# State-space loop: VectorE's product with C stands between the two scans of a step

## The chip, the cores and the metric

## The reference, cut to what matters

The program is four stages on 8192 tokens of width 256: a gated linear recurrence, a layer of experts, a state-space block (Mamba-like), and the experts again. Only the third is touched. With `u` the convolved and gated input, `delta` a positive step size for each token and channel, and 16 states `n` for each of 512 channels, it computes

```python
dA = jnp.exp(delta[..., None] * A)
dBu = delta[..., None] * Bm[:, :, None, :] * u[..., None]
def step(h, inp):
    dA_i, dBu_i, C_i = inp
    h = dA_i * h + dBu_i
    y = jnp.einsum('bdn,bn->bd', h, C_i)
    return (h, y)
...
return y + u * D          # then: y * silu(res) @ W_out
```

## The kernel before, in words

`state_space_block` walks the tokens in 16 chunks of 512 (`NH`; a sequence of 1024 is two chunks, so an odd chunk starts from the state that the even one left). A chunk has 32 steps (`STEPS`). Steps 0 to 15 are the 16 states for the first 256 channels, steps 16 to 31 the same for the other 256; channels lie on the partitions, two groups of 128 (j = 0, 1), tokens along the free dimension. One step of one state costs:

- POOL, L1427: `dbu`, the product of `du` = delta·u with B, 128x1024, into one of six buffers of the ring `hc` (`RING = 6`). It needs the addition of the step six earlier to be done (`added`).
- ACT, L1572 (`decay`): exp(A·delta), 128x512 for each j, into one of three PSUM banks (`BANKS = 3`). The decay of scan q waits until scan q − 3 is done, since it takes its bank. In step m ACT issues first the copies that empty PE's side banks, then the decays of scans 2m+3 and 2m+4, then other work.
- DVE, L1846: two scans along the tokens, `scan(m, 0)` and `scan(m, 1)`, in place in `hc`.
- DVE, L1852 (`keep_carry`), in even chunks only: the last column of both scans is kept for the next chunk. It is issued one step late, behind `scan(m, 0)`.
- The product with C, in place in `hc`, 128x1024. In states 2, 5, 8, 11 and 14 (`BY_POOL`) POOL does it (L1437), in the other 11 DVE does (L1861, `times_c`), one step late. For DVE's product PE first spreads the row of C over the partitions into the one bank `ps_c` (L1747, `spread_c`); this is PE's last work in a step, and it needs the product before to be done.
- PE, L1740 (`add`): eight transposes that add the product to `ps_y`, three steps late (`ADD_LAG = 3`).

Between them stands the work for the next chunk and for the one before, at fixed steps (`FILLS`): PE's transposes, projections, convolutions, and so on into two side banks (L1679 to L1716), and ACT's copies out of them (L1461 to L1496). Two places matter later. In step 17, behind its decays, ACT has `silus`: it waits until the last convolution has been read out, then a function table load, silu of the next chunk's `xc` and of this chunk's gates `sres` (L1502 to L1507, the last in `sres` at L1506), and a table load back. In step 19, DVE's `gated` (L1870) takes the finished half sum out of `ps_y` with that gate; PE can start the next half sum (L1727) only behind it. From there to step 24 PE and ACT alternate on the next chunk's `xdbl` and `delta` (L1657, L1665, L1697 on PE; L1477, L1515 to L1525, L1482 on ACT).

The order on each engine is the order of the Python loops; no planner moves anything. Waits that the text names: `times_c(m)` waits for `c_done`, for both scans of m, and in even chunks for `carried` of step m, that is for L1852; `spread_c` waits for `times_c_dve`.

Of the kernel before, what the change touches and what calls it, by code (L numbers as in the profile page):

```python
# [1177 lines left out]
def state_space_block(nc, x_in, x_out, w):  # L1178
# [3 lines left out]
    LAST = NH * STEPS  # L1182
# [60 lines left out]
    def by_pool(m):  # L1243
        return m % NS in BY_POOL
# [6 lines left out]
    with ExitStack() as ctx:  # L1251
# [535 lines left out]
        def _(eng):  # L1787
# [50 lines left out]
            def scan(m, j):  # L1838

                H, s = divmod(m, STEPS)  # L1840
                if j == 0:
                    eng.wait_ge(dbu_ready, m + 1)
                eng.wait_ge(a_ready, 2 * m + j + 1)
                first = carry[:, s, j:j + 1] if H % 2 else 0.0
                h = hc[:, m % RING, j]
                eng.tensor_tensor_scan(h, ps_a[:, (2 * m + j) % BANKS], h, first, ALU.mult, ALU.add).then_inc(scanned, 1)  # L1846

            def keep_carry(m):

                H, s = divmod(m, STEPS)  # L1850
                eng.wait_ge(scanned, 2 * m + 2)
                eng.tensor_reduce(carry[:, s], hc[:, m % RING, :, CH - 1:CH], AX_X, ALU.add).then_inc(carried, 1)  # L1852

            def times_c(m):

                eng.wait_ge(c_done, dve_before[m] + 1)
                eng.wait_ge(scanned, 2 * m + 2)
                if m // STEPS % 2 == 0:
                    eng.wait_ge(carried, STEPS * (m // STEPS // 2) + m % STEPS + 1)
                h = hc[:, m % RING]  # L1860
                eng.tensor_tensor(h, h, ps_c[:, :].unsqueeze(1).broadcast_to([P, 2, CH]), ALU.mult).then_inc(times_c_dve, 1)  # L1861

            def gated(turn):

                H, i = divmod(turn, 2)
                eng.wait_ge(added, NS * (turn + 1))
                eng.wait_ge(gates_ready, H + 1)
                if turn >= 1:
                    wait_filled(eng, (turn - 1) // 2, "back", 1 if turn % 2 else 3)
                eng.tensor_tensor(yg[:, :, :], ps_y[:, :, :], sres[:, H % 2, :, 2 * i * P:2 * i * P + 2 * P],  # L1870
                                  ALU.mult).then_inc(y_read, 1)

            for m in range(LAST + ADD_LAG + 1):
                H, s = divmod(m, STEPS)
                if s == ADD_LAG and H >= 1:
                    gated(2 * H - 1)
                if s == NS + ADD_LAG and H < NH:
                    gated(2 * H)
                if m < LAST:
                    scan(m, 0)  # L1880
                if 1 <= m <= LAST and (m - 1) // STEPS % 2 == 0:
                    keep_carry(m - 1)
                if m < LAST:
                    scan(m, 1)
                if 1 <= m <= LAST and not by_pool(m - 1):
                    times_c(m - 1)

def program(nc, w, out):
# [63 lines left out]
```

## Time and profile before

| | |
|---|---|
| median of 3 runs | 4242.51 us (4239.73 to 4248.79) |
| the profiled execution | 4243.13 us, span 4241.4 us |
| state-space loop in it | about 1664 to 3472 us |
| busy share of the whole span | PE 86%, DVE 63%, ACT 45%, POOL 52% |
| mean granted TensorE clock | 0.88 of full speed |

Times in the profile are microseconds from the start of the span. "Idle before" is how long the engine stood still ahead of the row's first instruction, and the name behind the arrow is what it waited for. A row of the timeline joins instructions of one kind that follow each other (x2, x3); its length then covers all of them. A chunk is counted from 0; chunk 6, which is read closely, starts with its first scan at 2346.3 us.

### The profile page before, as it was taken

How to read it: one execution, taken by the hardware profiler on the slowest of the kernel's cores; microseconds unless marked ns; L12 is line 12 of the kernel's file. 1: busy time of each engine (PE TensorE's matmuls, PEld its weight loads, DVE VectorE, ACT ScalarE, POOL GpSimd, SP SyncE). 2: the span in 40 equal slices, each digit the busy share in tenths (PEclk: the TensorE clock that was granted, in tenths of full speed). 3: DMA queues.
4: the chain of work that ended last, by engine and by line, in shares of the span. 5: the costliest groups of instructions: out<-in, count | busy, mean ns of one | idle time of the engine just before them, and what ended most of it. 6: DMA issues, size and time to landing. Idle time of an engine off the chain costs nothing. (4 is left out here: it accounts for less than half of the span.)

```text
span 4241.4 us, 47648 instructions
## 1 busy us (share of the span) xinstructions
PE 3634.0 (86%) x16090; PEld 2384.1 (56%) x16090; DVE 2669.9 (63%) x4154; ACT 1905.8 (45%) x2906; POOL 2195.5 (52%) x1158
## 2 busy tenths in 40 slices
PE   6999999872999977888988888888888868189999
PEld 3555555572766653555555555555555557176666
DVE  5555555378311115889999999999998977841111
ACT  3333333120221115777777777777777742021221
POOL 1111111101334323999999999999999970043332
PEclk8999999855799987889898999999998875569999
DMA  1111100150244441000000000000000006024443
GB/s 63 30 30 38 36 30 20 55 171 6 50 123 125 103 107 63 6 15 16 5 11 15 16 16 16 16 15 16 15 16 11 11 16 200 1 53 101 120 124 67
DMA packets 195571, 206.55 MB, mean 49 GB/s; under 512 B 37824, under 2 KB 182080, under 8 KB 195408
## 3 DMA queue, kind: packets, MB, share of 16 engines
q1 hardware_dynamic: 170832, 169.87, 13.0%
q0 software_dynamic: 24576, 34.62, 4.5%
q8 instruction: 89, 1.46, 0.1%
q14 instruction: 74, 0.61, 0.0%
HBM read 153.01 MB, written 51.45 MB: 48 GB/s over the span
## 5 line engine op out<-in xcount | busy, mean ns | idle before, releaser
L1427 POOL TENSOR_TENSOR b_hc<-b_du,b_b_all 128x1024 f32<-128x1024 f32 x512 | 1199.5, 2372 | 116.5 <-PE b_ps_y L1740 102.5
L1572 ACT ACTIVATE b_ps_a<-b_delta,b_a_log 128x512 f32<-128x512 f32 x1024 | 687.8, 690 | 255.3 <-DVE b_hc L1846 251.0
L1740 PEld LDWEIGHTS b_ps_y<-b_ident,b_hc 128*128 128x128 f32 x4096 | 547.1, 157 | 198.7 <-issue 88.7
L1846 DVE TENSOR_TENSOR_SCAN b_hc<-b_ps_a,b_carry,b_hc 128x512 f32<-128x512 f32 x512 | 625.6, 1272 | 47.6 <-ACT b_ps_a L1572 28.2
L1740 PE MATMUL b_ps_y<-b_ident,b_hc 128*128 128x128 f32 x4096 | 616.7, 300 | 33.3 <-POOL b_hc L1437 33.3
L1846 DVE TENSOR_TENSOR_SCAN b_hc<-b_ps_a,b_hc 128x512 f32<-128x512 f32 x512 | 608.0, 1216 | 48.5 <-ACT b_ps_a L1572 27.3
L1861 DVE TENSOR_TENSOR b_hc<-b_hc,b_ps_c 128x1024 f32<-128x1024 f32 x352 | 423.6, 1203 | 52.1 <-PE b_ps_c L1747 51.0
L1437 POOL TENSOR_TENSOR b_hc<-b_hc,b_c_some 128x1024 f32<-128x1024 f32 x160 | 379.3, 2371 | 7.2 <-DVE b_carry L1852 3.7
L231 POOL TENSOR_TENSOR a_sq<-a_hs 128x1024 f32<-128x1024 f32 x16 | 31.0, 1935 | 675.3 <-DVE a_hs L506 675.3
L370 PE MATMUL a_ring<-a_h,a_w_mlp 128*128 128x512 f32 x768 | 344.5, 597 | 5.7 <-DVE a_h L477 5.7
L1646 PE MATMUL b_side<-b_xin,b_diag_conv 128*128 128x512 f32 x512 | 243.7, 599 | 4.5 <-ACT b_xin L1469 2.1
L825 ACT ACTIVATE f_hid<-f_ring,f_b 128x512 f32<-128x512 f32 x128 | 88.0, 688 | 350.5 <-PE f_ring L906 350.5
L825 ACT ACTIVATE g_hid<-g_ring,g_b 128x512 f32<-128x512 f32 x128 | 87.9, 688 | 349.8 <-PE g_ring L906 349.8
L287 ACT ACTIVATE a_g<-a_ring,a_table 128x512 f32<-128x512 f32 x96 | 66.0, 687 | 377.9 <-PE a_ring L370 377.9
L766 POOL DMA_INDIRECT x<-f_ye,f_scatter_at x64 | 101.1, 1580 | 254.3 <-DVE f_ye L1166 252.4
L766 POOL DMA_INDIRECT out<-g_ye,g_scatter_at x64 | 101.0, 1579 | 253.4 <-DVE g_ye L1166 249.4
L370 PEld LDWEIGHTS a_ring<-a_h,a_w_mlp 128*128 128x128 f32 x768 | 141.4, 192 | 157.4 <-issue 147.3
L312 PE MATMUL a_ring<-a_h_cols,a_w_proj 128*128 128x512 f32 x512 | 227.1, 602 | 2.6 <-DVE a_w_proj L398 2.6
L906 PE MATMUL f_ring<-f_xe,f_w 128*128 128x512 f32 x512 | 225.1, 598 | 0.9 <-DVE f_xe L1153 0.9
L906 PE MATMUL g_ring<-g_xe,g_w 128*128 128x512 f32 x512 | 224.0, 596 | 0.9 <-DVE g_xe L1153 0.9
L925 PE MATMUL f_ps_y<-f_w,f_hid 128*128 128x256 f32 x1024 | 223.7, 379 | 0.0
L925 PE MATMUL g_ps_y<-g_w,g_hid 128*128 128x256 f32 x1024 | 223.7, 379 | 0.0
(387 smaller groups left out, 5958.5 us busy)
## 6 DMA issues: line engine op xcount, KB each, us to landing
f_w<-in_f_w SPq DMA_DIRECT2D x32, 1024.0 KB, 7.9
g_w<-in_f_w SPq DMA_DIRECT2D x32, 1024.0 KB, 7.7
b_xr<-x SPq DMA_DIRECT2D x17, 512.0 KB, 4.4
a_xt<-in_x SPq DMA_DIRECT2D x16, 512.0 KB, 4.0
a_xr<-in_x SPq DMA_DIRECT2D x16, 512.0 KB, 4.6
x<-a_yt SPq DMA_DIRECT2D x16, 512.0 KB, 3.2
f_xt<-x SPq DMA_DIRECT2D x16, 512.0 KB, 4.5
rows_tab<-f_xn SPq DMA_DIRECT2D x16, 512.0 KB, 3.2
```

Of the source, the lines that this page charges most:

```text
L312: mm = eng.matmul(ring[:, j % RING], w_proj[:, kb, j // 2, (j % 2) * P:(j % 2) * P + P], h_cols[:, kb], start=kb == 0, stop=kb == KD - 1)
L370: mm = eng.matmul(ring[:, s % RING], w_mlp[:, kb, s % 2, j * P:j * P + P], h2[:, kb], start=kb == 0, stop=kb == KD - 1)
L766: eng.indirect_dma_start(out=x_tab, out_offset=bass.IndirectOffsetOnAxis(ap=scatter_at[:, at.parity, s:s + 1], axis=0), in_=ye[:, at.parit ...
L906: mm = eng.matmul(ring[:, j % RING], w1[:, at.parity, kb, j * P:j * P + P], xe[:, kb], start=kb == 0, stop=kb == KD - 1)
L925: mm = eng.matmul(ps_y[:, s % 2, 0:D], hid[:, j, s * P:s * P + P], w2[:, at.parity, j], start=j == 0, stop=j == KF - 1)
L1427: eng.tensor_tensor(hc[:, u % RING], du[:, Hu % 2, 2 * i:2 * i + 2], b_all[:, n].unsqueeze(1).broadcast_to([P, 2, CH]), ALU.mult).then_inc ...
L1437: eng.tensor_tensor(hc[:, u % RING], hc[:, u % RING], c_some[:, k].unsqueeze(1).broadcast_to([P, 2, CH]), ALU.mult).then_inc(times_c_pool, 1)
L1572: eng.activation(ps_a[:, q % BANKS], delta[:, H % 2, 2 * i + j], ACT.Exp, scale=a_log[:, 2 * i + j, n:n + 1]).then_inc(a_ready, 1)
L1646: mm = eng.matmul(side[:, b], diag_conv[:, k, tap], xin[:, k, tap:tap + CH], start=tap == 0, stop=tap == KC - 1)
L1740: mm = eng.matmul(ps_y[:, t, j * P:j * P + P], hc[:, m % RING, j, t * P:t * P + P], ident[:, :], start=False, stop=m % NS == NS - 1, is_tr ...
L1846: eng.tensor_tensor_scan(h, ps_a[:, (2 * m + j) % BANKS], h, first, ALU.mult, ALU.add).then_inc(scanned, 1)
L1861: eng.tensor_tensor(h, h, ps_c[:, :].unsqueeze(1).broadcast_to([P, 2, CH]), ALU.mult).then_inc(times_c_dve, 1)
```

## The change: what it does, and the diff

In DVE's loop the call of `times_c(m - 1)` moves from behind `scan(m, 1)` to between `keep_carry(m - 1)` and `scan(m, 1)`. Nothing is added or removed, no wait is edited, and PE, ACT, POOL and SP have the same instructions in the same order.

```diff
                     scan(m, 0)
                 if 1 <= m <= LAST and (m - 1) // STEPS % 2 == 0:
                     keep_carry(m - 1)
+                if 1 <= m <= LAST and not by_pool(m - 1):
+                    times_c(m - 1)
                 if m < LAST:
                     scan(m, 1)
-                if 1 <= m <= LAST and not by_pool(m - 1):
-                    times_c(m - 1)
```

VectorE's row in steps 15 to 19 of an odd chunk, before. The scans are the rows of L1846 (x4: two steps), L1861 is the product of the step before, L1870 is `gated`:

```order
L1846 SCALAR_TENSOR_TENSOR b_hc<-b_ps_a,b_carry,b_hc 128x512 x4
L1861 TENSOR_TENSOR b_hc<-b_hc,b_ps_c 128x1024
L1846 SCALAR_TENSOR_TENSOR b_hc<-b_ps_a,b_carry,b_hc 128x512 x2
L1861 TENSOR_TENSOR b_hc<-b_hc,b_ps_c 128x1024
L1846 SCALAR_TENSOR_TENSOR b_hc<-b_ps_a,b_carry,b_hc 128x512 x2
L1861 TENSOR_TENSOR b_hc<-b_hc,b_ps_c 128x1024
L1870 TENSOR_TENSOR b_yg<-b_ps_y,b_sres 128x1024
```

The same place of VectorE's row in the changed kernel:

```order
L1846 SCALAR_TENSOR_TENSOR b_hc<-b_ps_a,b_carry,b_hc 128x512 x4
L1861 TENSOR_TENSOR b_hc<-b_hc,b_ps_c 128x1024
L1846 SCALAR_TENSOR_TENSOR b_hc<-b_ps_a,b_carry,b_hc 128x512 x2
L1861 TENSOR_TENSOR b_hc<-b_hc,b_ps_c 128x1024
L1846 SCALAR_TENSOR_TENSOR b_hc<-b_ps_a,b_carry,b_hc 128x512 x2
L1861 TENSOR_TENSOR b_hc<-b_hc,b_ps_c 128x1024
L1846 SCALAR_TENSOR_TENSOR b_hc<-b_ps_a,b_carry,b_hc 128x512
L1870 TENSOR_TENSOR b_yg<-b_ps_y,b_sres 128x1024
```

The rows between products look alike, but stand for other scans. Before, the x2 between the first two products is scan(17, 0) and scan(17, 1); now it is scan(16, 1) and scan(17, 0), and scan(17, 1) has come behind the product of step 16. The last scan of step 18 stands alone ahead of `gated`.

VectorE's row in an even chunk, before, where the kept column (L1852) comes between the two scans of a step:

```order
L1861 TENSOR_TENSOR b_hc<-b_hc,b_ps_c 128x1024
L1846 SCALAR_TENSOR_TENSOR b_hc<-b_ps_a,b_hc 128x512
L1852 TENSOR_REDUCE b_carry<-b_hc 128x2
L1846 SCALAR_TENSOR_TENSOR b_hc<-b_ps_a,b_hc 128x512
L1861 TENSOR_TENSOR b_hc<-b_hc,b_ps_c 128x1024
```

And in the changed kernel:

```order
L1861 TENSOR_TENSOR b_hc<-b_hc,b_ps_c 128x1024
L1846 SCALAR_TENSOR_TENSOR b_hc<-b_ps_a,b_hc 128x512 x2
L1852 TENSOR_REDUCE b_carry<-b_hc 128x2
L1861 TENSOR_TENSOR b_hc<-b_hc,b_ps_c 128x1024
```

Here the product now comes directly behind the reduction L1852 for whose counter it waits; before, a scan lay between the two.

## Rows read from the trace of the kernel before

**Rows 1.** Busy time of each engine, the state-space loop's stretch
```profile
core 0: us, PE busy (x) PEld busy (x) DVE busy (x) ACT busy (x) POOL busy (x), PEclk, DMA share, GB/s
1664.00:3472.00 1808.00, 1555.59 (x7191) 1006.37 (x7190) 1642.23 (x1662) 1320.68 (x2099) 1695.13 (x732) 0.90 0.04 13
```
**Rows 2.** Waits in that loop: total us, times, longest us
```profile
POOL b_hc L1427 <- PE b_ps_y L1740: 102.5, 58, 4.6
...
PE b_ps_y L1727 <- DVE b_yg L1870: 46.2, 16, 3.1
PE b_ps_c L1747 <- DVE b_hc L1861: 45.5, 54, 4.6
```
**Rows 3.** TensorE's timeline, chunk 6, steps 4 and 5
```profile
start us, us, engine line op out<-in xcount [idle before <-releaser]
2365.54 0.39 PE L1747 MATMUL b_ps_c<-b_parts,b_pick 96*128 96x512 bf16 x1 [0.39 <-DVE b_hc L1861]
2366.73 1.09 PE L1740 MATMUL b_ps_y<-b_ident,b_hc 128*128 128x128 f32 x8 [0.81 <-POOL b_hc L1437]
```
**Rows 4.** GpSimd's timeline, chunk 6, second half
```profile
2425.12 4.71 POOL L1427 TENSOR_TENSOR b_hc<-b_du,b_b_all 128x1024 f32<-128x1024 f32 x2
2433.03 2.35 POOL L1427 TENSOR_TENSOR b_hc<-b_du,b_b_all 128x1024 f32<-128x1024 f32 x1 [3.20 <-PE b_ps_y L1740]
...
2441.60 2.37 POOL L1427 TENSOR_TENSOR b_hc<-b_du,b_b_all 128x1024 f32<-128x1024 f32 x1 [1.61 <-PE b_ps_y L1740]
2444.59 2.37 POOL L1427 TENSOR_TENSOR b_hc<-b_du,b_b_all 128x1024 f32<-128x1024 f32 x1 [0.61 <-PE b_ps_y L1740]
```
**Rows 5.** ScalarE's timeline, chunk 6, step 17 (silus)
```profile
2405.05 0.69 ACT L1572 ACTIVATE b_ps_a<-b_delta,b_a_log 128x512 f32<-128x512 f32 x1 [0.49 <-DVE b_hc L1846]
...
2405.90 1.28 ACT L1503 ACT_TABLE_LOAD   x1
2407.19 1.91 ACT L1503 ACTIVATE b_xc<-b_xc 128x2048 f32<-128x2048 f32 x1
2409.01 1.90 ACT L1506 ACTIVATE b_sres<-b_sres 128x2048 f32<-128x2048 f32 x1
```
**Rows 6.** VectorE's timeline, chunk 6, steps 17 to 19
```profile
2402.62 1.22 DVE L1846 TENSOR_TENSOR_SCAN b_hc<-b_ps_a,b_hc 128x512 f32<-128x512 f32 x1
2403.76 0.13 DVE L1852 TENSOR_REDUCE b_carry<-b_hc 128x2 f32<-128x2 f32 x1
2403.80 1.22 DVE L1846 TENSOR_TENSOR_SCAN b_hc<-b_ps_a,b_hc 128x512 f32<-128x512 f32 x1
2404.93 1.20 DVE L1861 TENSOR_TENSOR b_hc<-b_hc,b_ps_c 128x1024 f32<-128x1024 f32 x1
...
2410.99 1.23 DVE L1870 TENSOR_TENSOR b_yg<-b_ps_y,b_sres 128x1024 f32<-128x1024 f32 x1 [1.33 <-issue]
```
**Rows 7.** TensorE's timeline, chunk 6, steps 18 to 24
```profile
2407.58 1.88 PE L1692 MATMUL b_side<-b_w_in,b_u_cols 128*128 128x512 f32 x4
2412.27 1.09 PE L1727 MATMUL b_ps_y<-b_ident,b_xc_d 128*128 128x128 f32 x8 [2.81 <-DVE b_yg L1870]
...
2429.39 0.42 PE L1665 MATMUL b_side<-b_parts,b_minus_low 96*96 96x512 bf16 x1 [2.00 <-ACT b_parts L1520]
...
2430.79 0.45 PE L1747 MATMUL b_ps_c<-b_parts,b_pick 96*128 96x512 bf16 x1
2431.03 1.91 PE L1740 MATMUL b_ps_y<-b_ident,b_hc 128*128 128x128 f32 x8
```
**Rows 8.** VectorE's timeline, chunk 6, steps 9 to 13
```profile
2379.51 2.37 DVE L1846 TENSOR_TENSOR_SCAN b_hc<-b_ps_a,b_hc 128x512 f32<-128x512 f32 x2
...
2385.26 1.21 DVE L1846 TENSOR_TENSOR_SCAN b_hc<-b_ps_a,b_hc 128x512 f32<-128x512 f32 x1
2386.39 1.20 DVE L1861 TENSOR_TENSOR b_hc<-b_hc,b_ps_c 128x1024 f32<-128x1024 f32 x1
...
2388.80 2.35 DVE L1846 TENSOR_TENSOR_SCAN b_hc<-b_ps_a,b_hc 128x512 f32<-128x512 f32 x2
2391.06 0.13 DVE L1852 TENSOR_REDUCE b_carry<-b_hc 128x2 f32<-128x2 f32 x1
2391.11 1.21 DVE L1846 TENSOR_TENSOR_SCAN b_hc<-b_ps_a,b_hc 128x512 f32<-128x512 f32 x1
2392.29 1.22 DVE L1861 TENSOR_TENSOR b_hc<-b_hc,b_ps_c 128x1024 f32<-128x1024 f32 x1
```
**Rows 9.** TensorE's timeline, chunk 6, steps 9 and 12
```profile
2382.13 0.38 PE L1747 MATMUL b_ps_c<-b_parts,b_pick 96*128 96x512 bf16 x1
...
2388.64 1.04 PE L1740 MATMUL b_ps_y<-b_ident,b_hc 128*128 128x128 f32 x8
2389.94 0.38 PE L1702 MATMUL b_side<-b_parts,b_pick 96*128 96x512 bf16 x1 [0.26 <-ACT b_b_all L1492]
2390.16 1.88 PE L1688 MATMUL b_side<-b_u_cols,b_w_in 128*128 128x512 f32 x4
2391.88 0.38 PE L1747 MATMUL b_ps_c<-b_parts,b_pick 96*128 96x512 bf16 x1
```
**Rows 10.** ScalarE's timeline, chunk 6, steps 11 and 12
```profile
2386.51 0.69 ACT L1572 ACTIVATE b_ps_a<-b_delta,b_a_log 128x512 f32<-128x512 f32 x1 [0.48 <-DVE b_hc L1846]
2388.62 0.69 ACT L1473 ACTIVATE b_xc<-b_side,b_tab 128x512 f32<-128x512 f32 x1 [1.42 <-PE b_side L1646]
2389.21 0.59 ACT L1492 ACTIVATE b_b_all<-b_side 128x512 f32<-128x512 f32 x1
```
**Rows 11.** VectorE's timeline, two dependent instructions ahead of the loop
```profile
1660.33 0.22 DVE L1803 SCALAR_TENSOR_TENSOR b_inv_sq<-b_mv,b_inv_sq 128x60 f32<-128x60 f32 x1 [31.91 <-ACT b_inv_sq L1554]
1660.58 0.19 DVE L1805 TENSOR_SCALAR b_inv_sq<-b_inv_sq 128x60 f32<-128x60 f32 x1
```
**Rows 12.** VectorE's timeline, chunk 6, step 2
```profile
2355.12 1.22 DVE L1846 TENSOR_TENSOR_SCAN b_hc<-b_ps_a,b_hc 128x512 f32<-128x512 f32 x1 [2.04 <-POOL b_hc L1427]
```
**Rows 13.** Engines in two like stretches, chunks 6 and 7 (columns of rows 1)
```profile
2412.00:2421.00 9.00, 8.73 (x46) 5.76 (x47) 8.96 (x12) 6.87 (x12) 8.55 (x5) 1.00 0.00 1
2525.00:2534.00 9.00, 8.82 (x40) 6.34 (x41) 8.83 (x9) 5.61 (x11) 7.66 (x4) 0.81 0.00 0
```
**Rows 14.** ScalarE's timeline, the gates' silu in chunks 7 and 8
```profile
2521.91 1.90 ACT L1506 ACTIVATE b_sres<-b_sres 128x2048 f32<-128x2048 f32 x1
...
2637.54 1.90 ACT L1506 ACTIVATE b_sres<-b_sres 128x2048 f32<-128x2048 f32 x1
```

## The prediction

> **What bounds the kernel now.** Only the state-space loop changes, so I read the busy time of its stretch first [rows 1]: of 1808 us POOL is busy 1695, DVE 1642, PE 1556, ACT 1321. Two engines stand above 90%. Three steps of a first half hold, on DVE, three pairs of scans with their reduction, 2404.93 − 2402.62 = 2.31 us each, and two products of 1.2 [rows 6]: 9.3 us. POOL has three products with B and one with C, some 2.35 each (4.71 for two) [rows 4]: 9.4. The two run at the same pace, so what DVE loses there it can hardly win back.
>
> The waits of the loop come next [rows 2]. POOL's only large wait is for PE's additions, which free its ring: 102.5 us in 58 waits. PE waits 46.2 us for `gated` in 16 waits, one per chunk.
>
> Then I followed one chunk's cycle back through the timelines. POOL works without a gap through the first half and stops in the second: at 2433.03 it had waited 3.20 us, later 1.61 and 0.61 [rows 4]. The addition that released it began at 2431.03, behind the spread and the `delta` product for which PE had waited 2.00 us on ACT [rows 7]. That work of PE and ACT is a chain without slack from the start of the second half sum at 2412.27, for which PE waited 2.81 us on `gated` [rows 7]. `gated`, at 2410.99, started when ACT's silu of the gates was ready: 2409.01 + 1.90 = 2410.91; its "issue" idle of 1.33 us is this wait [rows 5, 6]. The silus stand behind the decay at 2405.05, which had waited for DVE's scan(17, 1), started at 2403.80 and done at 2405.02 [rows 5, 6]. So one scan of DVE, the second of step 17, starts the chain on which the rest of the chunk hangs, and POOL's catch-up ties the next chunk to that one: DVE waits 2.04 us for POOL in step 2 [rows 12]. A microsecond more before scan(17, 1) ends is a microsecond more per chunk, 16 times.
>
> **The change part by part.**
>
> *Scan(17, 1) comes behind a product.* The product of step 16 now stands ahead of it. Where the product started, at 2404.93, scan(17, 1) had started 1.13 us before [rows 6]; a product takes about as much from start to start. Its spread is long done. Cost: 1.13 us per chunk.
>
> *The product is wanted 1.13 us earlier than PE delivers its row.* In step 9 the spread ends at 2382.13 + 0.38 = 2382.51 [rows 9]. In step 12 it ends at 2391.88 + 0.38 = 2392.26, and the product starts at 2392.29, with nothing to spare [rows 8, 9]. Now DVE would want that product when scan(13, 0) ends, at 2391.15 [rows 8]. It stands for 2392.29 − 2391.15 = 1.14 us, and scan(13, 1) and all behind it are late by that. The earlier product does not help, because PE is not waiting for one there: between 2388.64 and the spread it adds, spreads C for POOL, and projects [rows 9]. The smaller stalls before (steps 3, 9, 10) lie inside this one: a delayed DVE finds later spreads ready.
>
> *A second turn through ACT.* PE's own step 12 waits 0.26 us for ACT's copy L1492, which stands behind the copy L1473 at 2388.62 [rows 9, 10]. The decay ahead of those two waits for scan(11, 1) and was done at 2387.20 [rows 10]. That scan ended at 2386.47 [rows 8]. Now the product of step 10 stands ahead of it (1.13), and so does the stall of step 9: scan(10, 0), the last of the pair at 2379.51, ends at 2381.88, and the spread comes 0.63 later [rows 8, 9]. With 0.12 for the wait of the next paragraph it ends at 2388.35. The decay (0.69) ends at 2389.04, and L1473 starts 0.4 us late. So do L1492, PE's row, and the spread. Cost 0.4 us more; bounds 0, if ACT finds its slack, and 0.7.
>
> *The product waits directly for the reduction.* In even chunks L1861 needs L1852's counter, and L1852 is now its direct forerunner. Without a wait an instruction starts ahead of its forerunner's written end (scan 2403.80 against 2403.76 + 0.13 = 2403.89, so 0.09 ahead) [rows 6]; with one, 0.03 behind (1660.58 against 1660.33 + 0.22) [rows 11]. That is 0.12 us for each product. Ahead of step 12 the stall covers it; products 13, 15 and 16 pay: 0.36 us in 8 chunks, 2.9 us.
>
> The row's gap is about 0.12 us. The Trainium skill (VectorE: DVE Perf Modes, "The DRAIN you can't avoid") says that the semaphore costs nothing extra between chained instructions. By that rule this term would be 0 and the sum 2.9 us less; rows 11 speak for a small price.
>
> *Behind step 19.* Scans of j = 1 come later here too, by 1 to 3 us against the chain: for instance in step 23 the spread ends at 2430.79 + 0.45 = 2431.24 [rows 7] and scan(24, 1) must wait for that product. ACT's decays wait for those scans, but ACT itself waits for PE in between. I take 0; if ACT's softplus slips by one product and POOL's with it, some 0.5 us a chunk, 8 us.
>
> *Where DVE's order could gain.* PE waits 45.5 us for products ahead of its spreads, 54 times [rows 2]. They lie in steps 0, 1 and 4; in step 4 PE waits 0.39, and the next addition then waits for POOL (0.81 us at 2366.73) [rows 3], and POOL does not wait for additions. I take 0 and keep the gain as a rival.
>
> Sum: 16 × (1.13 + 1.14 + 0.4) = 42.7, with 2.9 makes 45.6 us. On the profiled execution's 4243.1 that is 4288.7; the median lies 0.6 below it, so **4288 us**.
>
> **The rivals.**
>
> *A: only the order counts.* If DVE has slack ahead of step 17 that I overlooked, the stalls at products 9 and 12 vanish and only the 1.13 us ahead of scan(17, 1) stays: 16 × 1.13 = 18 us, 4261. For it: DVE has 166 us without work in the loop [rows 1], ten a chunk. Against it: it lies in other steps, as that of step 2 [rows 12].
>
> *B: faster.* Each product is done one scan earlier, so PE's spreads and additions can go earlier, and POOL's ring is freed earlier. It decides if POOL's waits of the second half [rows 4] end in additions that are late for a product of DVE. Then each chunk gains at most one scan, 16 × 1.13 = 18 us: 4224. For it: PE's 45.5 us of waiting for products. Against it: the row ahead of the addition at 2431.03 is PE's own work after a wait for ACT, not for DVE [rows 7].
>
> *C: nothing.* If the silus' delay is swallowed because POOL is ahead by several buffers at step 19, the chunk's end doesn't move: 4243. Against it are POOL's waits on PE in the same chunk, 5.4 us in rows 4.
>
> *D: the clock.* In chunk 6 the granted clock is 1.00 (2.4 GHz) behind `gated`; in the same stretch of chunk 7, behind 3 us of idle PE, it is 0.81, a mixture of 2.4 and 1.2 GHz [rows 13]. The gates' silus lie 2521.91 − 2409.01 = 112.9 us apart from chunk 6 to 7, and 2637.54 − 2521.91 = 115.6 from 7 to 8 [rows 5, 14]. The slow piece costs some 2.7 us a chunk. PE's idle ahead of L1727 would grow from 2.8 to 5.5 us. If ten more chunks then lose 2.7 to 3.3 us, that is 30 more: 4318. The Trainium skill (TensorE: Matmul & The Clock Gate, "What's actually happening") says that the array's clock falls to half after idleness. The trace agrees as far as chunk 7's 0.81 goes.
>
> **How the numbers follow.** My forecast (4288, own range 4272 to 4300) has 0.50; A 0.17; D 0.15; C 0.10; B 0.08. A change under 0.2%, about 8 us, cannot be told from none here. Slower is the forecast, A and D, 0.82; same 0.10; faster 0.08. The range reaches from below A, 4252, to above D, 4330; C and B are left out.
>
> **What would show it.** The silus should lie about 115.5 us apart where they were 112.9. DVE's waits for PE's spread should grow well beyond one per chunk, and appear at the products of steps 9 and 12. PE's wait for `gated` should grow from 46 us by over 16 × 2, or the clock should show the loss. POOL's waits for additions should grow by about the whole 45 us, and PE's waits for products shrink without effect. If POOL's waits don't grow, C or B is right. If DVE never stalls at product 12, A is.

## The result, and the profile after

The changed kernel takes 4380.3 us (median of 4 runs, 4379.9 to 4383.0) against 4243.4 for the kernel before (4 runs): ratio 1.0323, interval 1.0308 to 1.0338, or 137 us more. The forecast was 4288 with a range up to 4330. The direction was right, the size three times too small, and the time lies outside the range.

From the page of the changed kernel, its span, the engines, and the groups of POOL's products, ACT's decays, the second scans, DVE's products and POOL's products with C:

```profile
span 4378.9 us, 47648 instructions
...
PE 3679.0 (84%) x16090; PEld 2414.7 (55%) x16090; DVE 2675.3 (61%) x4154; ACT 1896.9 (43%) x2906; POOL 2197.1 (50%) x1158
...
L1427 POOL TENSOR_TENSOR b_hc<-b_du,b_b_all 128x1024 f32<-128x1024 f32 x512 | 1198.6, 2362 | 182.7 <-PE b_ps_y L1740 166.3
L1572 ACT ACTIVATE b_ps_a<-b_delta,b_a_log 128x512 f32<-128x512 f32 x1024 | 693.7, 689 | 497.0 <-DVE b_hc L1846 496.2
...
L1861 DVE TENSOR_TENSOR b_hc<-b_hc,b_ps_c 128x1024 f32<-128x1024 f32 x352 | 427.2, 1214 | 261.0 <-PE b_ps_c L1747 248.9
```

DVE's products and ACT's decays have hardly become slower: a product takes 1214 ns (1203 before), a decay 689 (690). The stretch of the loop, in the columns of [rows 1]:

```profile
1661.70:3608.70 1947.00, 1601.92 (x7196) 1037.71 (x7195) 1647.31 (x1662) 1312.29 (x2099) 1696.24 (x732) 0.87 0.04 12
```

It is 139 us longer than before, with the same instruction counts. DVE is busy 1647 us as before (1642), POOL 1696 (1695): on these two all of the loss is idle time. PE's busy time is 46 us more and its granted clock 0.87 for 0.90, a first sign that the clock has a part in it.

The waits of the loop, after (total us, times, longest us), to be read against [rows 2]:

```profile
ACT b_ps_a L1572 <- DVE b_hc L1846: 496.2, 402, 4.1
DVE b_hc L1861 <- PE b_ps_c L1747: 248.9, 165, 3.4
POOL b_hc L1427 <- PE b_ps_y L1740: 166.3, 89, 5.1
...
PE b_side L1702 <- ACT b_b_all L1492: 114.1, 94, 4.3
...
PE b_ps_y L1727 <- DVE b_yg L1870: 84.7, 16, 5.4
POOL b_hc L1437 <- DVE b_carry L1852: 63.1, 41, 5.2
...
PE b_ps_c L1747 <- DVE b_hc L1861: 33.0, 27, 4.6
```

The same waits before, of which the rows ahead of the prediction show only POOL's and PE's:

```profile
ACT b_ps_a L1572 <- DVE b_hc L1846: 251.0, 368, 3.5
...
PE b_side L1702 <- ACT b_b_all L1492: 71.1, 48, 4.1
...
DVE b_hc L1861 <- PE b_ps_c L1747: 50.7, 38, 1.8
```

Three waits form a ring: ACT waits for a scan of DVE (+245 us), PE for a copy of ACT (+43 at L1492 alone), DVE for a spread of PE (+198). The wait of DVE is the one that costs, since DVE has no spare time in the first half. It comes 165 times, ten a chunk, where it came 38 times before and the forecast's sum pays for one late spread a chunk. The next rows show why it returns.

VectorE's timeline, after, chunk 6, steps 6 to 13. The products are those of steps 6, 7, 9 and 12; a row x2 is the second scan of one step and the first of the next:

```profile
2425.58 1.22 DVE L1861 TENSOR_TENSOR b_hc<-b_hc,b_ps_c 128x1024 f32<-128x1024 f32 x1 [0.67 <-PE b_ps_c L1747]
2426.72 2.33 DVE L1846 TENSOR_TENSOR_SCAN b_hc<-b_ps_a,b_hc 128x512 f32<-128x512 f32 x2
2428.96 0.13 DVE L1852 TENSOR_REDUCE b_carry<-b_hc 128x2 f32<-128x2 f32 x1
2429.22 1.22 DVE L1861 TENSOR_TENSOR b_hc<-b_hc,b_ps_c 128x1024 f32<-128x1024 f32 x1
2430.36 2.33 DVE L1846 TENSOR_TENSOR_SCAN b_hc<-b_ps_a,b_hc 128x512 f32<-128x512 f32 x2
...
2435.89 1.22 DVE L1861 TENSOR_TENSOR b_hc<-b_hc,b_ps_c 128x1024 f32<-128x1024 f32 x1 [0.86 <-PE b_ps_c L1747]
...
2446.20 1.22 DVE L1861 TENSOR_TENSOR b_hc<-b_hc,b_ps_c 128x1024 f32<-128x1024 f32 x1 [0.86 <-PE b_ps_c L1747]
```

ScalarE's timeline, after, the same time:

```profile
2431.61 0.69 ACT L1572 ACTIVATE b_ps_a<-b_delta,b_a_log 128x512 f32<-128x512 f32 x1 [1.84 <-DVE b_hc L1846]
2432.24 0.67 ACT L1473 ACTIVATE b_xc<-b_side,b_tab 128x512 f32<-128x512 f32 x1
2432.81 0.58 ACT L1496 ACTIVATE b_c_some<-b_side 128x512 f32<-128x512 f32 x1
```

TensorE's timeline, after, the same time:

```profile
2433.54 0.38 PE L1702 MATMUL b_side<-b_parts,b_pick 96*128 96x512 bf16 x1 [1.28 <-ACT b_c_some L1496]
2433.76 1.88 PE L1688 MATMUL b_side<-b_u_cols,b_w_in 128*128 128x512 f32 x4
2435.47 0.38 PE L1747 MATMUL b_ps_c<-b_parts,b_pick 96*128 96x512 bf16 x1
```

From product to product it reads so. The product of step 6 starts at 2425.58; scan(8, 1) is the first of the pair at 2430.36 and ends near 2431.58. The decay at 2431.61 waits for it, and behind that decay, in ACT's order, stand the copies L1473 and L1496, done at 2433.39. PE's side bank is free then; its row, its projection and the spread follow, and the spread ends at 2435.85. The product of step 9 starts at 2435.89. That is 10.31 us for three steps, where the instructions of DVE alone need 9.3: 6.0 on DVE, 1.8 on ACT, 2.5 on PE. The product of step 9 is then late, so scan(11, 1) behind it is late, and the circle turns again: the product of step 12 starts at 2446.20, another 10.31 us on.

Before, scan(7, 1) stood ahead of the product of step 6 and scan(8, 1) ahead of that of step 7. VectorE, before, chunk 6, the product of step 6 and scan(8, 1):

```profile
2373.68 1.19 DVE L1861 TENSOR_TENSOR b_hc<-b_hc,b_ps_c 128x1024 f32<-128x1024 f32 x1
...
2375.97 1.21 DVE L1846 TENSOR_TENSOR_SCAN b_hc<-b_ps_a,b_hc 128x512 f32<-128x512 f32 x1
```

ScalarE, before, the decay behind that scan and the copy behind the decay:

```profile
2377.22 0.69 ACT L1572 ACTIVATE b_ps_a<-b_delta,b_a_log 128x512 f32<-128x512 f32 x1 [0.49 <-DVE b_hc L1846]
2378.88 0.69 ACT L1473 ACTIVATE b_xc<-b_side,b_tab 128x512 f32<-128x512 f32 x1 [0.97 <-PE b_side L1646]
```

From the start of the product to the end of scan(8, 1) it took 2375.97 + 1.21 − 2373.68 = 3.5 us, a product and a scan less than the 6.0 now. With the same 1.8 on ACT and 2.5 on PE the way round was 7.8 us. That is 1.5 under 9.3, and DVE never saw it; the copy L1473 waited 0.97 us for PE's projection, not for the scan. The change puts 2.5 us on the way round: it pushed a hidden circle over the pace of the engine that it runs through.

The half sum's end, ScalarE, after, chunk 6, step 17:

```profile
2461.83 0.69 ACT L1572 ACTIVATE b_ps_a<-b_delta,b_a_log 128x512 f32<-128x512 f32 x1 [1.77 <-DVE b_hc L1846]
...
2465.78 1.89 ACT L1506 ACTIVATE b_sres<-b_sres 128x2048 f32<-128x2048 f32 x1
```

VectorE:

```profile
2467.76 1.23 DVE L1870 TENSOR_TENSOR b_yg<-b_ps_y,b_sres 128x1024 f32<-128x1024 f32 x1 [2.32 <-issue]
```

TensorE:

```profile
2469.05 1.97 PE L1727 MATMUL b_ps_y<-b_ident,b_xc_d 128*128 128x128 f32 x8 [5.34 <-DVE b_yg L1870]
```

The chunk's first scan starts at 2397.62 here, 2346.21 before. The decay that waits for scan(17, 1) starts 64.2 us behind it, where it was 58.8 before [rows 5]. PE stands idle for 5.34 us ahead of L1727 instead of 2.81 [rows 7], and the eight matmuls take 1.97 us instead of 1.09. The engines in the stretch behind it, in the columns of [rows 13]:

```profile
2465.30:2474.00 8.70, 4.95 (x26) 4.70 (x27) 5.74 (x8) 7.85 (x10) 3.57 (x2) 0.61 0.00 1
```

A granted clock of 0.61 is mostly the lower level, 1.2 GHz; in chunk 6 it was 1.00 before. The chunks are 123.2 us (even) and 122.5 us (odd) long now; before, nine of the fifteen took 112.5 to 112.9, five 115.9 and the first 109.4 (from first scan to first scan). The lower clock behind `gated` has spread: in the nine us from the start of the half sum (L1727) the granted clock was 0.81 in five of the first 15 chunks before and 1.00 in the others; now it is 0.69 to 0.77 in all 15.

### The profile page after: what moved, and what is told of

Read it like the earlier page. It is cut to its first block and busy times, and to the rows that moved or that the text cites. A ratio compares the mean times of both kernels' runs of the same rounds, so it can differ in the third digit from the quotient of the medians.

```text
span 4378.9 us, 47648 instructions
## 1 busy us (share of the span) xinstructions
PE 3679.0 (84%) x16090; PEld 2414.7 (55%) x16090; DVE 2675.3 (61%) x4154; ACT 1896.9 (43%) x2906; POOL 2197.1 (50%) x1158
## 5 line engine op out<-in xcount | busy, mean ns | idle before, releaser
L1740 PEld LDWEIGHTS b_ps_y<-b_ident,b_hc 128*128 128x128 f32 x4096 | 567.2, 160 | 153.9 <-issue 116.0
L1740 PE MATMUL b_ps_y<-b_ident,b_hc 128*128 128x128 f32 x4096 | 626.3, 304 | 1.4 <-POOL b_hc L1437 1.4
L1846 DVE TENSOR_TENSOR_SCAN b_hc<-b_ps_a,b_carry,b_hc 128x512 f32<-128x512 f32 x512 | 622.3, 1264 | 1.9 <-POOL b_hc L1427 1.7
L1846 DVE TENSOR_TENSOR_SCAN b_hc<-b_ps_a,b_hc 128x512 f32<-128x512 f32 x512 | 595.8, 1206 | 2.7 <-POOL b_hc L1427 2.5
L1861 DVE TENSOR_TENSOR b_hc<-b_hc,b_ps_c 128x1024 f32<-128x1024 f32 x352 | 427.2, 1214 | 261.0 <-PE b_ps_c L1747 248.9
L1437 POOL TENSOR_TENSOR b_hc<-b_hc,b_c_some 128x1024 f32<-128x1024 f32 x160 | 378.1, 2363 | 79.4 <-DVE b_carry L1852 63.1
L1702 PE MATMUL b_side<-b_parts,b_pick 96*128 96x512 bf16 x336 | 142.1, 446 | 175.0 <-ACT b_b_all L1492 118.6
```

Source lines behind the costliest of these rows:

```text
L1437: eng.tensor_tensor(hc[:, u % RING], hc[:, u % RING], c_some[:, k].unsqueeze(1).broadcast_to([P, 2, CH]), ALU.mult).then_inc(times_c_pool, 1)
L1740: mm = eng.matmul(ps_y[:, t, j * P:j * P + P], hc[:, m % RING, j, t * P:t * P + P], ident[:, :], start=False, stop=m % NS == NS - 1, is_tr ...
```

## The experiments

"More" and "less" are differences of medians to the kernel before in the same batch; beside them stands the ratio with its interval.

**The new order in one half only.** Steps 0 to 15, then steps 16 to 31. `early` decides where the product stands:

```diff
+                early = s < NS          # second kernel: s >= NS
+                if 1 <= m <= LAST and not by_pool(m - 1) and early:
+                    times_c(m - 1)
                 if m < LAST:
                     scan(m, 1)
-                if 1 <= m <= LAST and not by_pool(m - 1):
+                if 1 <= m <= LAST and not by_pool(m - 1) and not early:
                     times_c(m - 1)
```

> The new order in steps 0 to 15 alone. Theory L (loop): a scan that comes late holds ScalarE at its decay, ScalarE's copies come late, TensorE waits for a side bank, the next spread of C comes late, and VectorE stands again; the stall recurs every three steps. The first half of a chunk then costs 3.5 us more, as in the changed kernel (56.8 against 53.1 us to step 16), 16 x 3.5 = 56 us: about 4299. Theory O (once, the prediction's): one stall per chunk, 16 x 1.5 = 25 us: about 4268. If the second half swallows what the first loses: 4243.

> The new order in steps 16 to 31 alone. Theory L: the second half of a chunk costs 69 - 59.6 = up to 7 us more where the first is as before, 16 x 5 to 7: 4323 to 4355, so more than the first half's share. Theory O: only the product of step 16 ahead of scan(17, 1) counts, 16 x 1.13 = 18 us: 4261.

Measured: 4328.4, 1.0204 (1.0187 to 1.0221), 87 more; and 4287.4, 1.0109 (1.0092 to 1.0125), 46 more. The sum is 133 of the 137. The first half, which holds neither the silus nor `gated`, costs nearly two thirds. The lower clock has a part in both numbers: behind `gated` it is at or below 0.83 in all 15 chunks of both kernels. An estimate of its price is 1.5 to 2.7 us for each of the ten chunks more, 15 to 27 us (1.5 from the 22 us that the matmuls below give back in 15 chunks, 2.7 from 115.6 − 112.9 [rows 5, 14]). Without it 60 us and more stay in the first half, so the place ahead of scan(17, 1) is not the main cost. DVE waits for PE's spreads 115.5 us in the one and 165.2 in the other.

**Only some products early.** First those that found their spread ready (behind steps 0, 1, 4, 7, 17 and 19), then those where DVE would stand (3, 6, 9, 12, 22, 23), by `early = s in (1, 2, 5, 8, 18, 20)` and `early = s in (4, 7, 10, 13, 23, 24)`.

> The new order for six of the 22 products of a chunk, those of steps 0, 1, 4, 7, 17 and 19, whose spread of C was done 1.4 to 3.8 us ahead of the product in the kernel before, so that VectorE does not stand at them. Theory L: no stall, so nothing starts the loop: 4243, within 10 us. Theory P (it is the place of the product itself that costs, by making the second scan late for ScalarE): 6/22 of 137 us = 37 us, about 4280.

> The new order for six other products, those of steps 3, 6, 9, 12, 22 and 23, whose spread of C was done only 0.04 to 0.95 us ahead of them before. Beside the run with the six ready ones (+32 us). Theory L: here VectorE stands at the spread as well as making the second scan late, so it costs clearly more than the ready six: +50 us or more, 4293. Theory P (only the place counts, each moved product costs the same): +32 to 37, 4275.

Measured: 4273.5, 1.0066 (1.0045 to 1.0088), 32 more; and 4277.3, 1.0081 (1.0064 to 1.0098), 37 more. An early product costs also where its own spread is ready. These two runs do not show why. That the next second scan comes late, and ACT with it, is one cause; the clock is another, since behind `gated` it is 0.81 to 0.84 in 14 and 15 of the first 15 chunks. By the same estimate that is 14 to 24 and 15 to 27 of the 32 and 37 us, and neither kernel was run with the clock held.

**The product of step 16 alone**, `early = s == 17`:

> The new order for one product of the 22 alone, that of step 16, ahead of scan(17, 1), on which ScalarE's decay and the silus stand. The prediction's first term: 1.13 us a chunk, 16 x 1.13 = 18 us: 4260. If the silus are not on the chunk's path: 4243. If one late scan starts a recurring stall: over 4275.

Measured: 4277.3, 1.0081 (1.0064 to 1.0098), 37 more, where the forecast's first term says 18. One product costs as much here as six did above, so the loss does not go by the number of products moved. The clock is the other part, as the matmuls below show.

**ACT's copies no longer behind the second scan.** The decays of a step are those of scans 2m+2 and 2m+3, where they were 2m+3 and 2m+4. So the copies of a step stand behind the decay that waits for scan(m − 1, 0), and no longer behind the one that waits for scan(m − 1, 1). In the changed kernel, then in the kernel before:

```diff
-                    for q in range(3):
+                    for q in range(2):
                         decay(q)
...
-                for q in (2 * m + 3, 2 * m + 4):
+                for q in (2 * m + 2, 2 * m + 3):
```

> The changed kernel, with ScalarE's decays shifted by one: in step m it issues those of scans 2m+2 and 2m+3 behind its copies, not 2m+3 and 2m+4. The wait for scan(m, 1) then stands behind the copies of step m+1, not ahead of them. Theory L: the copies are no longer late, and at least two thirds of the loss come back: about 4290 or below. Theory D (the loss is VectorE standing at spreads that TensorE could not deliver earlier anyway, ScalarE has no part in it): 4380, within 15 us.

> Control: the kernel before, with the decays shifted by one on ScalarE (2m+2 and 2m+3 behind the copies of step m). Theory L: the shift repairs what the late second scan broke, and there is little of it here: 4243, within 10 us. Theory G (the shift is a gain of its own, of 120 us in any kernel): 4125. Between them would mean that part of what it gave back in the changed kernel was not the change's loss.

Measured: 4259.8, 1.0040 (1.0025 to 1.0054), 18 more; and 4228.7, 0.9970 (0.9957 to 0.9982), 12 less. With this shift the changed order costs 30 us instead of 137. DVE's wait for spreads is nearly back where it was, in the changed kernel with the shift:

```profile
ACT b_ps_a L1572 <- DVE b_hc L1846: 224.6, 345, 2.4
...
DVE b_hc L1861 <- PE b_ps_c L1747: 59.5, 57, 1.7
PE b_side L1702 <- ACT b_b_all L1492: 56.4, 48, 3.2
```

All three waits of the ring fell, though DVE's order is the changed one. This shows the circle as the main cost of the whole change. The second kernel is faster than both kernels of the case; in it DVE waits 7.5 us for spreads:

```profile
DVE b_hc L1861 <- PE b_ps_c L1747: 7.5, 16, 0.5
```

**Another link of the circle cut.** In the changed kernel PE's spread is issued right behind the addition, ahead of the rows and projections that wait for ACT:

```diff
                 if 0 <= m - ADD_LAG < LAST and not turned:
                     add(m - ADD_LAG)
+                if m < LAST and not by_pool(m):
+                    spread_c(m)
...
                 if 0 <= m - ADD_LAG < LAST and turned:
                     add(m - ADD_LAG)
-                if m < LAST and not by_pool(m):
-                    spread_c(m)
```

> The changed kernel with TensorE's spread of C ahead of its fills in each step, right behind the addition. Theory D/L: VectorE's 249 us of standing at the spread go, and with them most of the loss: 4290 or below. Theory H (head of line): the spread waits for the product before, and now the fills stand behind it; the side banks are then late for ScalarE and the gain is eaten: 4340 or more.

Measured: 4301.2, 1.0140 (1.0123 to 1.0156), 61 more; 76 of the 137 us come back. The waits in it:

```profile
PE b_ps_c L1747 <- DVE b_hc L1861: 108.8, 94, 10.9
DVE b_hc L1861 <- PE b_ps_c L1747: 75.3, 74, 1.8
```

DVE's wait fell from 249 to 75 us, but PE now stands ahead of its spreads for DVE's products, 109 us where it was 33, and holds up its own work. So neither theory's number came: the link is part of the circle, and this way of cutting it costs a new wait.

**Idle-time matmuls.** In step 19, ahead of the turned addition, PE multiplies into the bank `ps_c`, which the next spread overwrites; nothing reads the products. They bridge PE's wait for `gated`. Three in the kernel with only the product of step 16 early, four in the changed kernel, two in the kernel before:

```diff
+            def warm(m, times):
+                after(eng, times_c_dve, dve_before[m])
+                for _ in range(times):
+                    eng.matmul(ps_c[:, :], ident[:, :], w_in[:, 0, 0:CH], start=True, stop=True)
...
+                if m < LAST and s == 19:
+                    warm(m, 3)
                 if 0 <= m - ADD_LAG < LAST and turned:
                     add(m - ADD_LAG)
```

> The new order for the product of step 16 alone (it cost 37 us), and while TensorE waits in step 19 for VectorE's gated it runs three matmuls 128x512 into the spread's free bank, whose result nothing reads. Theory K (half of the 37 us is TensorE's clock, which fell to 1.2 GHz behind the longer wait in all chunks instead of in five): the slow stretch behind gated is gone in all 16, and with it also the one that five chunks had before: 1.2 us a chunk late, less 5 x 3: about 4245 to 4262. Theory N (the clock has no part): 4277.

> The changed kernel with four such matmuls in the wait of step 19, which has grown to 5.3 us. Theory K: every chunk loses its 6.8 us stretch at 1.2 GHz behind gated, some 3 us of work: 16 x 3 = 48 us, 4332. If the loss is the recurring stall alone: 4380.

> Control: the kernel before with two such matmuls in TensorE's wait of step 19. Theory K: the five chunks of 115.9 us fall to 112.6: 5 x 3.3 = 16 us, 4226. Theory N: 4243, or slower by the matmuls where they make the half sum late.

Measured: 4255.5, 1.0037 (1.0024 to 1.0049), 15 more than before, so 22 less than without them; 4346.2, 1.0245 (1.0228 to 1.0263), 105 more than before where it was 137, so 32 less; 4231.9, 0.9978 (0.9969 to 0.9988), 9 less than before. Extra work in front of a waiting chain made all three kernels faster. The stretches behind `gated` in chunks 6 and 7, product of step 16 early, without the matmuls:

```profile
2419.60:2428.60 9.00, 7.91 (x33) 5.70 (x34) 8.96 (x11) 5.90 (x9) 7.18 (x4) 0.81 0.00 1
2535.60:2544.60 9.00, 7.20 (x32) 5.62 (x33) 8.46 (x8) 6.60 (x10) 7.11 (x4) 0.81 0.00 0
```

And with them:

```profile
2412.10:2421.10 9.00, 8.05 (x45) 5.45 (x45) 8.97 (x11) 7.09 (x11) 7.17 (x4) 1.00 0.01 3
2528.10:2537.10 9.00, 8.81 (x46) 5.84 (x47) 8.98 (x9) 6.80 (x12) 7.70 (x4) 1.00 0.01 2
```

TensorE ahead of these stretches in chunk 6, without:

```profile
2420.69 1.64 PE L1727 MATMUL b_ps_y<-b_ident,b_xc_d 128*128 128x128 f32 x8 [4.15 <-DVE b_yg L1870]
```

And with. This kernel has lines added above these, so that here L1747 is the extra matmuls (three, which the trace has as six), L1868 the product with C and L1877 `gated`:

```profile
2409.40 2.84 PE L1747 MATMUL b_ps_c<-b_w_in,b_ident 128*128 128x512 f32 x6 [0.37 <-DVE b_hc L1868]
2413.20 1.09 PE L1727 MATMUL b_ps_y<-b_ident,b_xc_d 128*128 128x128 f32 x8 [0.95 <-DVE b_yg L1877]
```

A wait of 4.15 us became two of 0.37 and 0.95 with 2.84 us of matmuls ahead of the second, the clock stayed at 1.00 (2.4 GHz), and L1727 took 1.09 us instead of 1.64. The Trainium skill (TensorE: Matmul & The Clock Gate, "What's actually happening") says that the array's clock falls to half after idleness; the traces agree.

**Both remedies together.** The shift of ACT's decays with three matmuls in the changed kernel, and with two in the kernel before:

> The changed kernel with ScalarE's decays shifted by one and three idle-time matmuls in TensorE's wait of step 19. Beside the same two edits on the kernel before. If the loss is made of three parts (ScalarE's copies held by a late scan, TensorE's clock, and the silus one operation of VectorE later), only the last is left: 16 x 1.2 to 1.5 = 19 to 24 us above that kernel, about 4245. If a fourth part is open, more than 35 us above it.

> The kernel before with both edits: decays shifted by one (4229 alone), two idle-time matmuls in step 19 (4232 alone). If the two gains add up: 4220. If they are one gain, the clock behind gated, which the shift alone already held in 15 chunks: 4227.

Measured: 4248.2, 1.0015 (1.0005 to 1.0024), 4 more; and 4229.4, 0.9967 (0.9955 to 0.9978), 15 less, which cannot be told from the 12 of the shift alone. With circle and clock both taken out, the changed order still costs 19 us. In the two traces a chunk takes 2.4 us more from its first scan to the start of scan(17, 1) (59.5 against 57.1, means over the chunks) and 1.3 less from there to the next chunk (54.5 against 55.8).

**A matmul at another place.** In the kernel before with the shift, one idle-time matmul ahead of the next `take_off` in step 23:

```diff
                     if s == 23:
+                        warm(m, 1)
                         take_off(H + 1, minus_low, mid_ready, low_left)
```

> A version meant to beat both: the kernel before with ScalarE's decays shifted by one (4229 us), and one matmul 128x512 in TensorE's wait of step 23 for ScalarE's copy of the middle part, behind which the clock is 1.2 GHz for 13.7 us in every chunk. If the clock holds: up to 15 x 5 us less, 4155 to 4200. If one matmul is too little to hold it: 4229, within 8 us.

Measured: 4259.9, 1.0048 (1.0031 to 1.0065), 19 more than before and 31 more than without the matmul. The matmul must wait for a product of DVE, which is late there (L1747 is the extra matmul and L1867 the product in this kernel):

```profile
PE b_ps_c L1747 <- DVE b_hc L1867: 28.5, 15, 1.9
```

It took a place on the chain instead of one in a gap; POOL's waits for additions went from 84.4 to 112.8 us. Nor did it hold the clock: the 13.7 us at a granted clock of 0.50 that chunk 6 has with the shift alone (2419.9 to 2433.6) are still there (2437.0 to 2450.7). A failed attempt.

**First half early, with the shift:**

> The new order in steps 0 to 15 alone (87 us slower than before) with the decays shifted by one. If the first half's loss is a closed circle of late second scan, held copy, late spread, standing product, the shift opens it and the kernel comes within 20 us of the shifted kernel before: 4229 to 4249. If VectorE's standing at the spreads alone makes the loss: 4300 or more.

Measured: 4268.2, 1.0063 (1.0046 to 1.0080), 24 more, and 36 above the shifted kernel before, each against its own batch. Expected was at most 4249. It even costs 6 us more than the whole changed order with the same shift. DVE's waits for spreads are small in it (20.1 us in 45 waits), so the circle is gone, but POOL still waits 110.4 us for additions, and the clock is lower. Behind `gated` it is 0.81 in 11 of the first 15 chunks (also 11 in the whole changed order with the shift), where the shifted kernel before has one such chunk. In chunk 7 PE stands 0.99, 0.50 and 1.93 us ahead of the half sum, the first two for products of DVE, and then has 0.81; the shifted kernel before stands 0.34, 0.26 and 1.93 us and has 1.00. By the estimate above these ten chunks are 15 to 27 of the 36 us. It was not run with matmuls, so this is not shown, and the rest stays open.

## Why the prediction was wrong, point by point

**The step that failed** is "The product is wanted 1.13 us earlier than PE delivers its row", with its last sentence: the smaller stalls "lie inside this one: a delayed DVE finds later spreads ready". It took the delivery times of the spreads from the trace before as fixed, and gave back the delay of one stall to the next. But they are not fixed: a spread stands behind PE's row, that behind ACT's copies, and these behind the second scan that the stall has just delayed. So the stall is paid anew every three steps. In chunk 6 it is 1.66, 0.67, 0.86 and 0.86 us at the products of steps 3, 6, 9 and 12. The forecast had 1.14 + 0.4 us a chunk, 25 us in all; the circle costs 96 to 107. These come from the shift of ACT's decays. With it the price of the changed order falls from 137.0 to 18.2 + 11.6 = 29.8 us (107 less), and with the matmuls in both from 105.3 + 9.0 = 114.3 to 4.0 + 14.8 = 18.8 (96 less). The first number still has a part of the clock in it, the second does not. With only the first half early the shift takes 51 us off, from 87 to 36.

"A second turn through ACT" was the same circle, seen once and stopped after one turn: 0.4 us a chunk, with 0.7 as its upper bound.

**Scan(17, 1) behind a product**, 16 × 1.13 = 18.1 us: its size fits. The product of step 16 alone costs, with the clock held in both kernels, 4255.5 − 4231.9 = 23.6 us. What is left of the whole change without circle and clock is 18.8 us, 1.18 a chunk. It cannot be pinned to this step, though: the kernel with only the first half early and the shift does not have this term and still loses 36 us to the shifted kernel before, each against its own batch; the clock may be up to 27 of these.

**The product behind the reduction.** Predicted a start 0.03 us behind the reduction's end, measured 0.13: 2429.22 against 2428.96 + 0.13 = 2429.09. With the 0.09 by which an instruction without a wait starts ahead, that is 0.22 us for each product instead of 0.12, so some 2.4 us more over the three paying products of eight chunks (3 × 8 × 0.10). The Trainium skill (VectorE: DVE Perf Modes, "The DRAIN you can't avoid") says of a chain of eight copies that the semaphore costs nothing extra. For a product behind a reduction of 0.13 us this trace does not agree, and the measurement decides.

**Behind step 19** I took 0 and gave 8 us as the upper end. The second half early costs 46 − 37 = 9 us more than its product of step 16 alone: the upper end was nearer.

**The clock** stood as a rival of its own, D, against the forecast. It was an addition. Its mechanism came as described: PE's idle time ahead of L1727 grew to 5.34 us (foreseen 5.5) and the clock fell to 0.61 in a chunk where it had been 1.00. It costs 137.0 − 114.3 = 23 us in the changed order, or 29.8 − 18.8 = 11 once the circle is gone. The sum should have carried it: the forecast's own longer idle time was its cause.

**The signs.** The silus of chunks 6 and 7 lie 122.2 us apart, not 115.5. DVE's waits for spreads grew as foreseen, but to ten a chunk and not at the steps named alone. PE's wait for `gated` grew from 46 to 85 us, over the 32 foreseen. POOL's waits for additions grew by 64 us rather than 45, and 59 more came at its products with C (63.1 us, a wait that before does not reach 4). PE's waits for products shrank from 45.5 to 33.0 us without effect. Of the rivals, A is out because DVE does stand at the product of step 12 (0.86 us), B and C by the time.

**What could have been read before.** The way round from one product to the next but one, through the scan, its decay, the copies behind it and PE's row, projection and spread, takes 7.8 us in the rows before. The change puts a product and a scan on it, 2.5 us, and 10.3 is above DVE's pace of 9.3. So the stall is 1 us every three steps and not once a chunk, some five times in a first half. As an estimate that is 5 us, with the product of step 16 then 6; measured were 64.2 − 58.8 = 5.4 more up to the decay behind scan(17, 1). The room on ACT was in the rows too: the copy L1473 stood 0.97 us for PE behind the decay ahead of it, and 1.42 three steps later [rows 10], and a scan that comes 2.5 us later uses that up.

## What to carry to other kernels

When a change delays an instruction, follow what waits for it all the way round, through each engine's order and not through its data alone: an engine that stands at a wait holds up unrelated work behind it. If the way comes back to the instruction that was delayed, compare its length with the pace of the slowest engine; as soon as it is longer the difference is paid at every turn, not once. A loss of this kind is mended where the circle is cheapest to cut (here letting ACT's decays run one scan less ahead gave back 119 us, an earlier spread on PE's side 76), and a cost of the clock belongs in the same sum as the idle time that causes it.

## What the runs showed of the hardware

Idle-time matmuls can pay for themselves: 2 to 4 of them a chunk gained 9, 22 and 32 us in three kernels, where they waited little (6.5 to 9.9 us in 16 waits); one that waited 28.5 us for a late product cost 31. PE waits of 4.15 and 5.34 us ahead of L1727 were followed by a granted clock of 0.81 and 0.61; before, it was 1.00 behind 2.81 us in chunk 6 and 0.81 behind 3.06 us in chunk 7 [rows 7, 13]; behind 0.95 us with the matmuls it was 1.00. A DVE instruction that waits for the counter of its direct forerunner started 0.13 us behind its end, 0.22 later than one that does not.

Open: how much of the 36 us that the first half early with the shift loses is the clock and what the rest is, and how the remaining 18.8 us divide between step 17 and other places.
